# A convolution as three sums on pairs of chunks, for the first channel of every other group too

**Profiler page.** How to read it: one execution, slowest core, us unless ns; L and a number is a source line. 1 busy time by engine, 2 the same in 40 slices (tenths; PEclk the granted TensorE clock), 3 DMA queues, 4 the chain that set the end, 5 groups by cost and what they waited for, 6 DMA issues and landing times.

```text
span 606.6 us, 11241 instructions
## 1 busy us (share of the span) xinstructions
PE 570.7 (94%) x3675; PEld 486.5 (80%) x3675; DVE 476.1 (78%) x940; ACT 254.2 (42%) x601; POOL 207.5 (34%) x127
## 2 busy tenths in 40 slices
PE   0498999999999999999999999999999999999995
PEld 0387888888888888878888798878888888888884
DVE  7875786888779887898778887798868887766875
ACT  4154632653354723644335542637226443322110
POOL 3300045433232434423344433223353333333433
PEclk9979999999999999999999999999999999999998
DMA  6278698999899999989999999989999999999843
GB/s 222 75 245 280 234 335 329 334 338 325 296 334 339 350 348 345 339 293 318 326 352 333 346 326 320 334 291 355 347 347 312 312 309 349 334 349 345 292 176 138
DMA packets 69512, 186.14 MB, mean 307 GB/s; under 512 B 8692, under 2 KB 40436, under 8 KB 57332
## 3 DMA queue, kind: packets, MB, share of 16 engines
q1 hardware_dynamic: 69492, 185.89, 86.8%
HBM read 151.14 MB, written 34.73 MB: 306 GB/s over the span
## 4 chain that ended last, share of the span: by engine, by line
PE 70%; DVE 15%; DMA 7%; issue 4%; ACT 2%; SPq 1%; DVEq 0%; ACTq 0%
PE y L1091 26%; PE y L1102 22%; PE bank_t L1136 7%; PE bias_p L1179 4%; PE bias_p L1181 4%; DMA us<-in_x_rev 4%; DVE u_lo L798 3%; DVE ph_int L635 2%; PE bank_s L1056 2%; DVE zs L881 1%; DMA filters<-k_parts 1%; PE bank_t L1155 1%; PE bank_s L1166 1%; DVE ph L639 1%; DMA toe<-filters 1%
## 5 line engine op out<-in xcount | busy, mean ns | idle before, releaser
L366 POOL TENSOR_TENSOR zs<-zs,xs 128x1024 f32<-128x1024 f32 x62 | 148.5, 2395 | 269.6 <-DVE zs L881 259.1
L1091 PE MATMUL y<-u_hi,toe 128*128 128x512 f32 (+3 forms) x768 | 209.4, 348 | 3.3 <-DMA toe<-filters 3.3
L1091 PEld LDWEIGHTS y<-u_hi,toe 128*128 128x128 f32 x768 | 136.5, 191 | 14.9 <-DMA toe<-filters 4.2
L1091 PE MATMUL y<-u_lo,toe 128*128 128x512 f32 (+3 forms) x384 | 133.3, 356 | 0.0
L1102 PE MATMUL y<-u_hi,toe_g 128*128 128x512 f32 x480 | 119.0, 321 | 0.0
L1102 PEld LDWEIGHTS y<-u_hi,toe_g 128*128 128x128 f32 x480 | 85.6, 189 | 5.2 <-issue 0.2
L452 ACT ACTIVATE u_hi<-us 128x2048 fp32r<-128x2048 f32 x32 | 61.2, 1914 | 62.9 <-DMA us<-in_x_rev 59.4
L798 DVE TENSOR_TENSOR u_lo<-us,u_hi 128x2048 fp32r<-128x2048 f32 x32 | 77.9, 2434 | 12.3 <-ACT u_hi L452 12.3
L881 DVE TENSOR_TENSOR zs<-zs,bias_p 128x1024 f32<-128x1024 f32 x62 | 75.3, 1214 | 5.1 <-PE bias_p L1181 5.1
L1091 PEld LDWEIGHTS y<-u_lo,toe 128*128 128x128 f32 x384 | 73.0, 190 | 7.9
L826 DVE TENSOR_TENSOR zs<-y,mask 128x512 f32<-128x512 f32 x68 | 46.8, 688 | 38.9 <-PE y L1091 38.7
(11 more groups left out here) (157 smaller groups left out, 787.7 us busy)
## 6 DMA issues: line engine op xcount, KB each, us to landing
us<-in_x_rev SPq DMA_DIRECT2D x32, 1024.0 KB, 11.4
toe_g<-filters SPq DMA_DIRECT2D x32, 1024.0 KB, 9.7
xs<-in_x SPq DMA_DIRECT2D x32, 1024.0 KB, 13.2
toe<-filters SPq DMA_DIRECT2D x31, 1024.0 KB, 6.0
out_dram<-zs SPq DMA_DIRECT2D x31, 1024.0 KB, 5.5
toe_f<-filters SPq DMA_DIRECT2D x60, 256.0 KB, 7.0
filters<-k_parts SPq DMA_DIRECT2D x32, 34.0 KB
out_dram<-zs SPq DMA_DIRECT2D x2, 512.0 KB, 2.7
```

What stands on the lines that cost most here:

```text
L366: nc.gpsimd.tensor_tensor(zs[k % 4][:, cs, :, :], zs[k % 4][:, cs, :, :], xs[k % 2][:, cs, :, :], ALU.add).then_inc(final, 1)
L1091: ins = nc.tensor.matmul(y[j][:, lo:hi, :], tiles[k % 2][:, part, d * P:(d + 1) * P], u[:, lo - d:hi - d, j, :], start=(n == 0), stop=(n = ...
```

**Old kernel.**

- time, median of 3 runs (lowest to highest): 613.18 us (610.62 to 617.85)
- time of the profiled execution: 608.85 us
- its span: 606.6 us
- TensorE matmuls busy, whole span: 570.7 us (94%)
- TensorE matmuls busy, from 40 to 580 us: 533.39 of 540.00 us
- VectorE, ScalarE, GpSimd busy: 476.1, 254.2, 207.5 us (78, 42, 34%)
- granted TensorE clock (share of 2.4 GHz), from 40 to 580 us: 1.00
- HBM traffic: 186.14 MB
- share of the 16 DMA engines' time taken by the main queue, whole span: 86.8%
- the same from 100 to 540 us: 93.2%, mean 331 GB/s
- idle of TensorE before a convolution, on its tiles' DMA: 3.3 us in all

**Reference program.**

```python
K = _get_kernel(log_dt, C, log_A_real, A_imag, L)       # one filter of 1024 taps per channel
y = irfft(rfft(u, n=2 * L) * rfft(K, n=2 * L))[..., :L]  # causal convolution
y = (y + u * D[:, None]) * mask                          # mask: position < length of the row
scores = softmax(y_flat @ router_weight.T + router_bias)
topk_w, topk_idx = top_k(scores, 8)
out = x + y_flat * topk_w.sum(-1) + w_dense @ expert_bias
```

**Patch.** In groups 1, 3, 5, ... 29 (`k % 4` in 1 and 3, and the group is one that has pairs) the first channel, too, is convolved by `middle`, `odds` and `evens`. For it SyncE loads 512 KB of even tiles (`toe_e`, one buffer, two transfers in runs of 512 bytes) ahead of the 1 MB of `toe`, which then holds tiles of differences; GpSimd adds a second set of pairs, ScalarE and VectorE split it, and ScalarE copies a second middle sum. `pairs`, `s_hi` and `s_lo` get a second copy each, and the scratch tiles of the start (`cx`, `qx`) move into `zs[2]`. In the order of SyncE the load of `us` for g+2 now comes ahead of the second channel's tiles of g+1. GpSimd waits, in the group before a changed one, until the new pairs are split before it adds the residual. Where `middle` and the others are not shown with minus lines, their old forms are those of the kernel above, for channel 1 alone.

```diff
+FIRST = (1, 3)
 ROUND = 1.5 * 2.0 ** 23
...
+        toe_g = [sb(f"toe_g{i}", [P, 2, L], F32R) for i in range(2)]
+        toe_e = sb("toe_e", [P, 2, HALF, P], F32R)
         toe_f = [sb(f"toe_f{i}", [P, 2, HALF, P], F32R) for i in range(2)]
-        toe_g = [sb(f"toe_g{i}", [P, 2, L], F32R) for i in range(2)]
-        pairs = sb("pairs", [P, HALF, B])
-        s_hi = sb("s_hi", [P, HALF, B], F32R)
-        s_lo = sb("s_lo", [P, HALF, B], F32R)
+        pairs = [sb(f"pairs{j}", [P, HALF, B]) for j in range(2)]
+        s_hi = [sb(f"s_hi{j}", [P, HALF, B], F32R) for j in range(2)]
+        s_lo = [sb(f"s_lo{j}", [P, HALF, B], F32R) for j in range(2)]
         zs = [sb(f"zs{i}", [P, NC, 2, B]) for i in range(4)]
         mask = sb("mask", [P, NC, B])
         len_i = sb("len_i", [P, B], I32)
...
+        def first_too(g, k):
+            return paired(g) and k % UNROLL in FIRST
...
-            def load_tiles(g, k):
+            def load_even_tiles(tile, g, channel, landed):
+                for part in range(2):
+                    sp.dma_start(tile[:, part, :, :].bitcast(F32), even_tiles[2 * g + channel][part])\
+                      .then_inc(landed, 16)
+            def load_first(g, it, k):
+                if first_too(g, k):
+                    if not (isinstance(g, int) and count(0, it, k) == 1):
+                        sp.wait_ge(middle_done[0], count(0, it, k) - 1)
+                    sp.wait_ge(filter_written, 16 * g + 16)
+                    load_even_tiles(toe_e, g, 0, e_loaded)
                 if not (isinstance(g, int) and g < 2):
                     sp.wait_ge(conv_half, 4 * g - 6)
-                sp.wait_ge(filter_written, 16 * g + 16)
-                sp.dma_start(toe[k % 2][:, :, :].bitcast(F32), toeplitz[2 * g]).then_inc(toe_loaded[k % 2], 16)
+                if not first_too(g, k):
+                    sp.wait_ge(filter_written, 16 * g + 16)
+                sp.dma_start(toe[k % 2][:, :, :].bitcast(F32), (difference if first_too(g, k) else toeplitz)[2 * g])\
+                  .then_inc(toe_loaded[k % 2], 16)
+            def load_second(g, k):
                 if paired(g):
                     if not (isinstance(g, int) and g < 3):
-                        sp.wait_ge(middle_done, g - 2)
-                    for part in range(2):
-                        sp.dma_start(toe_f[k % 2][:, part, :, :].bitcast(F32), even_tiles[2 * g + 1][part])\
-                          .then_inc(f_loaded[k % 2], 16)
+                        sp.wait_ge(middle_done[1], g - 2)
+                    load_even_tiles(toe_f[k % 2], g, 1, f_loaded[k % 2])
                 if not (isinstance(g, int) and g < 2):
                     sp.wait_ge(conv_half, 4 * g - 4)
                 sp.dma_start(toe_g[k % 2][:, :, :].bitcast(F32), (difference if paired(g) else toeplitz)[2 * g + 1])\
...
                 if there(g + 1):
-                    load_tiles(g + 1, k + 1)
+                    load_first(g + 1, it, k + 1)
                 if there(g + 2):
+                    if first_too(g, k):
+                        sp.wait_ge(s_ready[0], count(0, it, k))
                     sp.wait_ge(u_lo_ready, g + 1)
                     if paired(g):
-                        sp.wait_ge(s_ready, g)
+                        sp.wait_ge(s_ready[1], g)
                     sp.dma_start(us[k % 2][:, :, :, :], x_rev[g + 2]).then_inc(u_loaded[k % 2], 16)
+                if there(g + 1):
+                    load_second(g + 1, k + 1)
                 if there(g - 1):
                     sp.dma_start(xs[(k - 1) % 2][:, :, :, :], x[g - 1]).then_inc(x_loaded[(k - 1) % 2], 16)
...
-            def add_pairs(g, it, k):
-
+            def add_pairs(g, it, k, j):
+                it, k = it + k // UNROLL, k % UNROLL
+                n = count(j, it, k)
                 pool.wait_ge(u_loaded[k % 2], 32 * it + 16 * (k // 2) + 16)
-                if not (isinstance(g, int) and g < 2):
-                    pool.wait_ge(s_lo_ready, g - 1)
-                nc.gpsimd.tensor_tensor(pairs[:, :, :], us[k % 2][:, 0::2, 1, :], us[k % 2][:, 1::2, 1, :],
-                                        ALU.add).then_inc(s_ready, 1)
+                if not (isinstance(g, int) and n == 1):
+                    pool.wait_ge(s_lo_ready[j], n - 1)
+                nc.gpsimd.tensor_tensor(pairs[j][:, :, :], us[k % 2][:, 0::2, j, :], us[k % 2][:, 1::2, j, :],
+                                        ALU.add).then_inc(s_ready[j], 1)
...
             def group(g, it, k):
+                if first_too(g + 1, k + 1):
+                    add_pairs(g + 1, it, k + 1, 0)
                 if paired(g + 1):
-                    add_pairs(g + 1, it + (k + 1) // UNROLL, (k + 1) % UNROLL)
+                    add_pairs(g + 1, it, k + 1, 1)
                 if k == 0 and there(g + UNROLL):
                     place_rates(it + 1)
+                if first_too(g + 1, k + 1):
+                    pool.wait_ge(s_lo_ready[0], count(0, it, k + 1))
                 if there(g - 2):
...
             def group(g, it, k):
                 if there(g + 1):
                     split(g + 1, it, k + 1)
+                if first_too(g, k):
+                    copy_middle(g, it, k, 0)
                 if there(g - 1):
                     act.wait_ge(logits_mm, g)
                     nc.scalar.activation(logit_t[:, :], logit_p, ACT.Identity, bias=rbias[:, 0:1])\
                       .then_inc(logit_t_ready, 1)
+                if first_too(g + 1, k + 1):
+                    split_pairs(g + 1, it, k + 1, 0)
                 if there(g - 1):
...
             def group(g, it, k):
                 tables_next = there(g + UNROLL - k)
                 if paired(g):
-                    split_pairs(g)
-                masked(g, it, k, 0, 0)
+                    split_pairs(g, it, k, 1)
...
                 if tables_next and k == 2:
                     make_tables(it + 1, 0, HB, *steady)
+                if first_too(g, k):
+                    masked_odds(g, it, k, 0)
                 if there(g - 2):
                     mix(g - 2, k - 2, 0)
+                if first_too(g + 1, k + 1):
+                    split_pairs(g + 1, it, k + 1, 0)
+                if there(g - 2):
                     scale(g - 2, k - 2, 1)
-                masked(g, it, k, 0, 1)
+                if first_too(g, k):
+                    masked_evens(g, k, 0)
+                else:
+                    masked(g, it, k, 0, 1)
                 if there(g - 2):
                     mix(g - 2, k - 2, 1)
                 if paired(g):
-                    masked_odds(g, k)
+                    masked_odds(g, it, k, 1)
                 else:
                     masked(g, it, k, 1, 0)
                 if there(g + 2):
...
+            def middle(g, it, k, j):
+                if j:
+                    pe.wait_ge(f_loaded[k % 2], 64 * it + 32 * ((k + 1) // 2))
+                else:
+                    pe.wait_ge(e_loaded, 32 * count(0, it, k))
+                pe.wait_ge(s_lo_ready[j], count(j, it, k))
+                pe.wait_ge(z_half, 4 * g - 2 + 2 * j)
+                tiles = toe_f[k % 2] if j else toe_e
+                terms(True, y[j][:, HALF:NC, :], lambda part, d: tiles[:, part, d, :], s_hi[j], s_lo[j])\
+                  .then_inc(middle_done[j], 1)
+            def odds(g, it, k, j):
+                tiles, loaded = ((toe, toe_loaded), (toe_g, g_loaded))[j]
+                pe.wait_ge(loaded[k % 2], 32 * it + 16 * (k // 2) + 16)
+                if j == 0:
+                    pe.wait_ge(u_lo_ready, g + 1)
+                pe.wait_ge(copied[j], count(j, it, k))
+                terms(False, y[j][:, HALF:NC, :], lambda part, d: tiles[k % 2][:, part, (2 * d + 1) * P:(2 * d + 2) * P],
+                      u_hi[k % 2][:, 0::2, j, :], u_lo[k % 2][:, 0::2, j, :]).then_inc(conv_half, 1)
+            def evens(g, k, j):
+                tiles = (toe, toe_g)[j]
+                terms(False, y[j][:, 0:HALF, :], lambda part, d: tiles[k % 2][:, part, 2 * d * P:(2 * d + 1) * P],
+                      u_hi[k % 2][:, 1::2, j, :], u_lo[k % 2][:, 1::2, j, :]).then_inc(conv_half, 1)
...
             def group(g, it, k):
-                convolve(g, it, k, 0, 0)
+                if first_too(g, k):
+                    middle(g, it, k, 0)
+                else:
+                    convolve(g, it, k, 0, 0)
                 if isinstance(g, int) and g == 0:
...
                     tokens(g - 1)
+                if first_too(g, k):
+                    odds(g, it, k, 0)
                 if paired(g):
-                    middle(g, it, k)
-                convolve(g, it, k, 0, 1)
+                    middle(g, it, k, 1)
+                if first_too(g, k):
+                    evens(g, k, 0)
+                else:
+                    convolve(g, it, k, 0, 1)
                 if there(g - 2):
                     bias(g - 2, 1)
                 if paired(g):
-                    odds(g, it, k)
+                    odds(g, it, k, 1)
```

(66 more changed lines are left out.)

**Predicted.** TensorE was taken to set the time from about 40 us on, the DMA queue close behind. Matmul savings of 12 to 15 us, mostly eaten by a queue shortage of 15 to 30 less 8, gave 612 us, range 599 to 630.

**After the run.** Run time went down by 0.87%.

With the change the kernel takes 606.66 us (median of 11 runs, 605.03 to 609.97) against 612.34 us before in the same comparison (11 runs): ratio 0.9913, 95% interval 0.9884 to 0.9941.

What follows compares the result with a forecast made beforehand.

Steps and rivals of the forecast that it cites:

- forecast of little change: Whole kernel: predicted 612 us, range 599 to 630; chance 0.27 of landing within 1% of before.
- one gain against one loss: Whole kernel: 12 to 15 us of matmul time saved, set against a DMA queue shortage of 15 to 30 us, less 8.
- What the sums save: TensorE, first channel of fifteen groups: 2304 fewer columns and cheaper drains save 0.8 to 1.0 us each, 12 to 15 in all.
- What is added on VectorE, ScalarE and GpSimd fits into their idle time: Changed groups: one added split, one copy and two short passes were claimed to cost no time.
- The queue is short and eats most of the gain: DMA queue: short by about 1.0 us a pair even if every gap closes, eating most of 12 to 15 us.
- a shortage of 15 to 30, less 8: DMA queue over the kernel: 15 to 30 us short, less 8 us paid once by tiles landing early.
- The price of the bytes: DMA queue, each changed group: 0.52 MB more in runs of 512 bytes, at 217 GB/s, costs about 2.4 us.
- The 628 us: Strongest way to slower: queue gaps all stay, the queue needs 1 us more per pair; slower by over 1% had 0.37.

**Why the forecast of little change came true, and what it had wrong.**

The measured time is 0.9% below that of before (606.66 against 612.34 us). The main cause is a sum of large parts that nearly cancel, shown by building the change up part by part. The kernel before took 611.5 us. With the new order of transfers alone it took 604.6 (6.9 gained); with the three sums added in the seven groups with `k % 4` = 3, 598.6 (6.0 gained); with them in the eight groups with `k % 4` = 1 too, but without the bytes of the first channel's even tiles from group 3 on, 601.1 (2.5 lost); with those bytes, the full change, 606.7 (5.6 lost). So the outcome was right in part by luck: the forecast set one gain against one loss, and of the four parts that were measured it had none in its size and place but the 6.0.

- **What the sums save: right in size, wrong in number of groups.** The prediction took 0.8 to 1.0 us in each of fifteen groups from columns and drains. A changed group with `k` = 3 became 0.80 us shorter (17.26 to 16.46 us between the starts of the router's matmuls), and group 29, the one with `k` = 1 that prepares no tables, 0.81. The looped groups with `k` = 1 became 0.27 us longer (17.97 to 18.24), although they have the same columns fewer.
- **"What is added on VectorE, ScalarE and GpSimd fits into their idle time": this step failed.** It was read from shares over the whole stretch (VectorE 78%). In the looped `k` = 1 groups VectorE also reduces the phases of the next tables, 2.5 us in three passes, and it has no gap from the split to the mix for which TensorE's second bias waits; TensorE waited there 0.43 us a group before the change already. A shorter TensorE list only waits longer: 10.9 us in six waits after, 2.7 before. The 0.27 us on top come from GpSimd's addition of pairs, which after the change lies beside other rows of VectorE: the split took 2.28 us in place of 2.98, the middle pass of the phases 1.53 in place of 0.56. With the mix put ahead of one masking (0.60 us from start to start), the one group in which these rows lay the same way lasted 17.66 us, 0.6 less than 18.25.
- **Of the 2.5 us lost without the added bytes, only part is shown to be VectorE's.** Between the two profiles it is 2.9: 1.6 in the six looped `k` = 1 groups, 0.8 given back by group 29, and 2.1 ahead of the router's third start (81.85 against 79.77 us). In that stretch TensorE's clock stood at 0.50 from 29 to 35 us in the one profile and at 1.00 in the other, and the fall came before the first transfer that differs was issued (36 us); it is not shown to come from the sums.
- **"The queue is short and eats most of the gain": the mechanism was right in part, its size was not.** Without the added bytes the kernel took 601.06 us, so they cost 5.6 us and not the 7 to 22 of the forecast (a shortage of 15 to 30, less 8). It did not show where the forecast looked, in TensorE waiting for tiles (2.4 us in all), but in the reversed input: it lands later, ScalarE's split waits for it (28.9 us in 12 waits with the bytes, 3.9 in one without), VectorE's split follows, and the mix is late in just the groups that have no slack. Three groups grew so by 5.4 us together, 3.4 of it at a halved clock. Either half of the bytes alone delayed no looped group. The share alone does not tell: it was 97.6% with the full change and 97.6% with the `k` = 3 sums alone, which lost nothing.
- **The price of the bytes was read from the wrong row.** The forecast took 2.4 us for 0.52 MB from a stretch of 1 us (317 to 318) at 217 GB/s and a share of 1.00, as one of runs of 512 bytes. All 53 packets in that stretch have 4 KB; those of 512 bytes follow from 318 us on. Over the whole kernel before, a packet of 512 bytes took 33.8 ns of one of the 16 DMA engines, which makes 2.2 us for 1024 of them: the price was near by luck. Without the bytes the queue's time fell from 91.3% of 604.7 us to 89.8% of 599.2, by 14 us or 1.0 for each of fourteen groups, less than half the price.
- **The clock.** After two of the idle times of TensorE behind a late mix (1.93 and 2.27 us) the granted clock fell to 0.50 of full speed, 1.2 GHz, and each fall lost 1.7 us of matmul time; after a third of 1.93 us it did not fall. The Trainium skill, "TensorE: Matmul & The Clock Gate", section "What's actually happening", says that a monitor sets the clock by how busy TensorE has lately been; the trace agrees in that both falls stand right behind an idle time, with 1.00 ahead of it.
- **What the prediction left out: the order of transfers.** It has no place in the forecast's sum. Sending the reversed input ahead of the second channel's tiles took ScalarE's wait for it from 59.4 us to 3.3 and the time from 611.5 to 604.6 us. (The scratch tiles had moved too; with them moved and the old order the wait was 78.2 us, so it is the order that ends it.) At the start the second split of VectorE began at 47.4 us in place of 52.1, and the first distance between groups fell from 17.91 to 15.87 us; these and a fall of the clock at about 30 us that the profile before has and that with the order alone has not explain the 4.2 us between these two profiles. The fall makes 1.7 us of it (the router's first start, 48.41 against 46.72) and came before the first moved transfer was issued (35.7 us), so this part is not shown to come from the order. The other 2.7 us of the difference of the medians are not in a profile, since that of before (608.85 us) was faster than its median.
- **The 628 us that the forecast named as its danger were met by another path.** With the sums in all fifteen groups and the old order the kernel took 630.22 us, 18.8 above before. The forecast had them from tiles that come late; TensorE waited for tiles 2.2 us there. It was the reversed input: ScalarE waited for it 78.2 us, and TensorE 13.6 us for the mix and 13.5 for ScalarE's copy of the logits, which ScalarE does after that split. So the number agrees by chance. The order is worth 6.9 us by itself and some 24 under the sums.

So the forecast was right in its outcome and in naming the queue, and owed the size to two omissions of opposite sign: a gain of 6.9 us not counted, and a group with a full VectorE taken for one with room. What stays open is the cause of the 2.7 us of the order's gain that no profile shows, and why one idle time of 1.93 us lets the clock fall and another does not.

**What to carry to other kernels.**

Where a loop's turns differ, read the slack turn by turn and not from shares: the new order with the sums only in the seven groups in which VectorE had room was worth 12.8 us, with the sums in all fifteen 5.7. On one in-order queue the place of a transfer can be worth as much as its size, as it was here: send first what has the longest chain of work behind it, here an input that two engines must split before a third can go on. When a change has two parts, price each by itself; a small second part may carry the result.

**What the runs showed of the hardware.**

The busiest 4 us of the kernel before (446 to 450) moved 429 GB/s, while 100 to 540 us averaged 331 there and 344 after, at 97.6% of the queue's time. A packet of 512 bytes took 33.8 ns of one of the 16 DMA engines in the mean of the kernel before, one of 4 KB 198 ns, one of 8 KB 320 ns; with all 16 at work that would be 242, 332 and 409 GB/s. The Trainium skill, "DMA: Bandwidth & Descriptors", section "Specifications", gives 435 GB/s as the ceiling of the fabric, with which the busiest 4 us agree (a single stretch of 1 us reads up to 459, at a share of 1.09), and 512 bytes as enough for full rate, which these runs do not bear out. A share near 1.00 stood for 217 GB/s in one stretch of 1 us (packets of 4 KB) and for 434 in another (8 KB).

VectorE's split of 2048 columns took 2.28 us as a rule and 3.23 us where GpSimd had begun to add pairs of chunks just before it (255.98 to 259.21 us after, with GpSimd's 1.28 us from 255.78). Where the split began first (326.97 us against 327.13) it kept its 2.28 us and GpSimd's addition took 4.14.
